# One signal of TensorE per expert step and per unit of values; the router's weights applied by VectorE to plainly gathered results

### Which function is being tuned?

```python
def ffn(x):                                   # router_w, gate_w, up_w, down_w
    probs = softmax(einsum('btd,de->bte', x, router_w))
    w, idx = top_k(probs, 2)
    w = w / sum(w)
    h = silu(einsum('btd,edf->ebtf', x, gate_w)) * einsum('btd,edf->ebtf', x, up_w)
    return einsum('ebtd,bte->btd', einsum('ebtf,efd->ebtd', h, down_w), combine(w, idx))

x = x + 0.5 * ffn(layernorm(x))
x = x + attention(layernorm(x))
x = x + 0.5 * ffn(layernorm(x))
```

### What does the change do?

Rows in the sorted buffer lose their 257th element, the router's weight: the second scatter of a row no longer waits for the first and for a rewrite of the weight, the evacuation of an expert's result becomes a plain copy, and VectorE multiplies by the weight when it adds a gathered result to `x`. Gathers of the first mixture write into four landing slots instead of adding into `x`, and their places in the order of the engines move. In the expert loop TensorE signals once, at the end of a step, in place of four times; the hidden transpose is now of tile s-2 and the down product of tile s-3, so a pool takes one step more. The value products signal once per unit (the last of up to four products) in place of each.

```diff
-            if n < q.nt:
-                nc.gpsimd.indirect_dma_start(out=xs[q.p][:], out_offset=place_of(q, 0, n), in_=rows_of(q)[:, n],
-                                             in_offset=None).then_inc(first_in[at % FR], 16)
-            if n >= SECOND:
-                t, was = n - SECOND, at - SECOND
-                pool.wait_ge(first_in[was % FR], 16 * (was // FR + 1))
-                nc.gpsimd.tensor_copy(rows_of(q)[:, t, D:D + 1], wgt[:, q.t0 + t:q.t0 + t + 1]).then_inc(second_set, 1)
-                pool.wait_ge(second_set, was + 1)
-                nc.gpsimd.indirect_dma_start(out=xs[q.p][:], out_offset=place_of(q, 1, t), in_=rows_of(q)[:, t],
-                                             in_offset=None).then_inc(scattered[q.p], 16)
+            nc.gpsimd.indirect_dma_start(out=xs[q.p][:], out_offset=place_of(q, k, t), in_=row(q, t),
+                                         in_offset=None).then_inc(scattered[q.p], 16)
...
-            if k == 1:
-                pool.wait_ge(acc_in[t], accumulated(0))
-            nc.gpsimd.indirect_dma_start(out=x[:, t // T, t % T], out_offset=None, in_=ys[q.p][:], in_offset=where,
-                                         compute_op=ALU.add).then_inc(acc_in[t], 16)
+            if j >= AR:
+                pool.wait_ge(res_done, j - AR + 1)
+            if j % (2 * T) == 0 and j >= 4 * T:
+                pool.wait_ge(proj_done, normed(j // (2 * T) - 1))
+            nc.gpsimd.indirect_dma_start(out=result_at(j), out_offset=None, in_=ys[q.p][:],
+                                         in_offset=where).then_inc(res_in[j % AR], 16)
...
-    GATHERS = {(0, 1): range(12, 16), (0, 2): range(16, 20), (0, 3): range(20, 26), (1, 1): range(26, 32)}
+    GATHERS = {(0, 1): range(12, 16), (0, 3): range(16, 20), (0, 4): range(20, 24), (1, 3): range(24, 28),
+               (1, 4): range(28, 32)}
...
+        def weighted_add(t, k, y):
+            return nc.vector.scalar_tensor_tensor(x[:, t // T, t % T], y, wgt[:, k, t:t + 1], x[:, t // T, t % T], ALU.mult,
+                                                  ALU.add)
+
+        def result(j):
+
+            t, k = pair(0, j)
+            dve.wait_ge(res_in[j % AR], 16 * (j // AR + 1))
+            if k == 1:
+                dve.wait_ge(res_done, j)
+            weighted_add(t, k, result_at(j)).then_inc(res_done, 1)
...
-            dve.wait_ge(y_ps, s + 1)
+            dve.wait_ge(step_done, stepped(s, 3))
...
-            nc.vector.tensor_scalar(yo(s), y_at(s), tile_at(q, s)[:, D:D + 1], None, ALU.mult).then_inc(y_evac, 1)
+            nc.vector.tensor_copy(yo(s), y_at(s)).then_inc(y_evac, 1)
...
-            if 12 <= i < 12 + T:
-                dve.wait_ge(acc_in[i - 12], accumulated(1))
-                norm_stats(stats, 0, i - 12, i - 12)
-            elif i == 16:
+            if 6 <= i < 6 + 2 * T:
+                result(i - 6)
+            if 14 <= i < 14 + T:
+                dve.wait_ge(res_done, T + i - 13)
+                norm_stats(stats, 0, i - 14, i - 14)
+            elif i == 18:
...
             for q, i, at in steps(n):
                 if has_tile(n, at):
-                    gate_up(q, at, e[at])
+                    ins = gate_up(q, at, e[at])
                 if has_tile(n, at + 2):
-                    tile_transposes(pool_of(at + 2), at + 2)
+                    ins = tile_transposes(pool_of(at + 2), at + 2)
                 if has_tile(n, at) and has_tile(n, at + 1):
                     load_expert(at + 1)
                 if has_tile(n, at - 2):
-                    down(q, at - 2, e[at - 2])
-                if has_tile(n, at - 1):
-                    h_transpose(at - 1)
+                    ins = h_transpose(at - 2)
+                if has_tile(n, at - 3):
+                    ins = down(q, at - 3, e[at - 3])
+                ins.then_inc(step_done, 1)
                 beside(q, i)
...
-            mm(o, v_at(g, 0)[:, keys], pT_at(tb, 1), False, j == i).then_inc(pv_done, 1)
+            ins = mm(o, v_at(g, 0)[:, keys], pT_at(tb, 1), False, j == i)
+            if j == i:
+                ins.then_inc(pv_done, 1)
```

### What did one profiled run look like?

The page is one execution under the profiler, slowest core; times in us unless marked ns, Lnnn a source line. Parts: engine busy times, 40 slices in busy tenths (PEclk is TensorE's granted clock), DMA queues, the critical chain, the costliest instruction groups (busy, mean ns, idle before and its releaser), DMA issues.

```text
span 902.9 us, 16817 instructions
## 1 busy us (share of the span) xinstructions
PE 804.8 (89%) x4840; PEld 681.4 (75%) x4840; DVE 653.4 (72%) x1592; ACT 574.5 (64%) x1536; POOL 453.3 (50%) x410
## 2 busy tenths in 40 slices
PE   3799899798999999999999999999898889899990
PEld 3677787587878788787888887878777667687880
DVE  5855565476887777788878878886878987656573
ACT  3355556576777777776778777678676556455550
POOL 1473505566585756753645546344443547103274
PEclk9999999998999999999999999999999989999995
DMA  9398942211010101100000000000000045347685
GB/s 299 109 306 269 275 146 88 65 19 19 7 18 14 24 1 19 19 1 1 1 1 1 1 1 1 1 2 2 7 1 1 1 151 177 114 146 209 182 254 179
DMA packets 52952, 70.73 MB, mean 78 GB/s; under 512 B 7552, under 2 KB 44672, under 8 KB 52480
## 3 DMA queue, kind: packets, MB, share of 16 engines
q1 hardware_dynamic: 40768, 47.61, 17.1%
q0 software_dynamic: 9216, 16.82, 7.6%
q10 hardware_dynamic: 2880, 5.24, 2.0%
HBM read 42.61 MB, written 27.03 MB: 77 GB/s over the span
## 4 chain that ended last, share of the span: by engine, by line
PE 50%; POOL 17%; issue 14%; DVE 9%; DMA 4%; ACT 4%; SPq 0%; ACTq 0%; DVEq 0%; POOLq 0%
PE ps L1637 42%; PE ps L1833 4%; POOL sb_x L1573 3%; POOL sb_ropeB L1582 3%; POOL sb_xf L1585 3%; POOL xs L1554 3%; POOL xs L1547 2%; PE ps L1691 2%; POOL sb_wF L1593 2%; DMA sb_x<-ys,sb_pos 1%; DVE sb_x L1433 1%; PE ps L1654 1%; DVE sb_nmax L1406 1%; DVE sb_wF L1413 1%; PE ps L1705 1%
## 5 line engine op out<-in xcount | busy, mean ns | idle before, releaser
L1637 PE MATMUL ps<-sb_wF 128*128 128x512 f32 (+2 forms) x1056 | 279.7, 387 | 13.8 <-DVE sb_wF L1423 7.2
L1637 PEld LDWEIGHTS ps<-sb_wF 128*128 128x128 f32 x1056 | 170.5, 192 | 28.4 <-issue 6.9
L1582 POOL TENSOR_TENSOR sb_ropeB<-sb_ropeB,sb_sin 128x512 f32<-128x512 f32 x80 | 109.6, 1370 | 146.1 <-ACT sb_ropeB L951 146.1
L971 ACT ACTIVATE sb_prob<-ps,sb_nmax 128x128 f32<-128x128 f32 (+3 forms) x256 | 134.5, 527 | 63.5 <-DVE sb_nmax L1406 62.1
L1637 PE MATMUL ps<-sb_wF,sb_wA 128*128 128x512 f32 x576 | 155.9, 406 | 7.2 <-ACT sb_ropeB L951 5.9
L1406 DVE TENSOR_REDUCE sb_nmax<-ps 128x1 f32<-128x128 f32 (+3 forms) x256 | 121.9, 483 | 48.5 <-PE ps L1637 46.5
L1593 POOL TENSOR_TENSOR sb_wF<-sb_xf,sb_wF 128x384 fp32r<-128x384 f32 (+1 forms) x75 | 85.6, 1141 | 119.5 <-ACT sb_wF L963 119.5
L1433 DVE SCALAR_TENSOR_TENSOR sb_x<-ps,sb_rinv,sb_x 128x256 f32<-128x256 f32 x256 | 122.5, 479 | 19.6 <-PE ps L1637 11.1
L1413 DVE TENSOR_TENSOR sb_wF<-ps,sb_wF 128x512 fp32r<-128x512 f32 x160 | 109.3, 683 | 32.2 <-ACT sb_wF L980 32.1
L1637 PE MATMUL ps<-sb_wA,sb_wF 128*128 128x256 f32 x768 | 117.4, 290 | 11.8 <-DVE sb_x L1433 11.5
L1637 PEld LDWEIGHTS ps<-sb_wA,sb_wF 128*128 128x128 f32 x768 | 108.4, 193 | 21.8 <-issue 14.1
(11 more groups left out here) (200 smaller groups left out, 1327.0 us busy)
## 6 DMA issues: line engine op xcount, KB each, us to landing
ys<-sb_wA_raw SPq DMA_DIRECT2D x124, 128.0 KB
sb_wF_raw<-xs SPq DMA_DIRECT2D x44, 128.5 KB, 3.1
sb_wA_raw<-xs SPq DMA_DIRECT2D x44, 128.5 KB, 2.5
sb_work<-xs SPq DMA_DIRECT2D x36, 128.5 KB, 2.9
sb_wA_raw<-in_wattn ACTq DMA_DIRECT2D x18, 256.0 KB, 4.7
sb_wF_raw<-in_wgu SPq DMA_DIRECT2D x4, 768.0 KB, 10.4
sb_wF_raw<-in_wdn SPq DMA_DIRECT2D x4, 768.0 KB, 17.1
sb_wA_raw<-in_wgu SPq DMA_DIRECT2D x4, 768.0 KB
```

The lines of the kernel that those rows point to most:

```text
L971: nc.scalar.activation(prob[k % 2][:, h, 0:(i + 1) * P], ps[:, bank_of((k * G + h) % (UB * G)), 0:(i + 1) * P], ACT.Exp, bias=nmax[:, k % ...
L1582: nc.gpsimd.tensor_tensor(ropeB[:, slot], ropeB[:, slot], sin[:], ALU.mult).then_inc(rope_mul, 1)
L1637: return nc.tensor.matmul(out, lhsT, rhs, start=start, stop=stop)
```

### What were the times without the change?

| what | value |
|---|---|
| time, median of 3 runs | 904.84 us (903.5 to 908.07) |
| time of the profiled execution | 904.67 us |
| its span, first to last instruction | 902.9 us |
| TensorE matmul busy | 804.8 us (89%) |
| VectorE busy | 653.4 us (72%) |
| ScalarE busy | 574.5 us (64%) |
| GpSimd busy | 453.3 us (50%) |
| mean granted TensorE clock | 0.976 |
| chain that ended last, by engine | PE 50%, POOL 17%, issue 14%, DVE 9% |

### What was expected?

The prediction took TensorE to bound the kernel where the change acts. Its terms, 2.5 + 1 + 1.5 + 2.5 + 1 - 2, made 6.5 us less: 898.5 us, range 887 to 907 us.

### Faster or slower?

Change in run time: +0.83%.

The changed kernel takes 912.77 us (median) against 904.88 us: 1.0083 times the time before, 95% interval 1.0064 to 1.0102. It is slower by 7.9 us where 6.5 us less was forecast. One timed execution of the changed kernel fell into a slower state (1022.8 us at a mean granted clock of 0.754), and the ratio leaves it out.

A forecast was written before the change was run, and what follows sets the result against it.

The forecast's parts named there:

- the opposite step: Expert loop: TensorE bounds the step, so three signals fewer give back 0.02 us a step over 124 steps, 2.5 us.
- The value products: Attention: fewer signals from the value products give back 1 us, a guess.
- fewer signals, same waits: Value products in attention: fewer signals counted as 1 us gained, with no longer wait counted against it.
- One more step for each drain: End of each expert loop: the added step of the drains costs 1 us.
- The drain of the first mixture: End of the first expert loop: its added step is part of the 1 us counted as cost for the drains.
- the later normalised batch: A normalised batch that comes later costs 1 us.
- the added multiply-adds of VectorE: VectorE: 32 added multiply-adds fall where TensorE is the busier engine and cost nothing.
- Scatters, gathers and the stall for gathered rows: Shorter wait for sorted rows 1.5 us, plain gathers at the start of attention 2.5 us, expert loop's longest stall 1 us, all gains.
- TensorE's wait for sorted rows: Pool 1: twenty-four rewrites of 0.19 us leave GpSimd, clearing most of TensorE's 1.6 us wait, 1.5 us gained.
- The longest stall on the evacuation: Expert loop: the 4.0 us stall, where VectorE stood for gathered rows and evacuated late, gives back 1 us.
- the way to 909 us: Expert loop: VectorE blocks on the first result, holding the loop some 8 us, not 4; expert steps gain nothing.

### Why was the prediction wrong?

**The main cause.** The changed kernel is slower because of the single signal at the end of an expert step. With the four signals put back, and nothing changed but the waits on them, it took 904.0 us in place of 912.8: 8.7 us less, more than the whole loss of 7.9 us. The prediction took the opposite step: TensorE fills the loop by itself, so fewer signals give back a little, 0.02 us a step or 2.5 us. Both halves of that failed.

- TensorE did not set the step before. Its step of 1.47 us was a loop over the one bank for results: evacuation by VectorE 0.48 us, 0.26 us until the weight load of the next down product, 0.74 us from there to the next evacuation. The prediction read the step off the timeline of TensorE alone, where the products, whose ends are modelled, seem to touch. With the evacuation turned into a plain copy of 0.42 us, alone in the kernel before (the router's weights are left out of the results by this), every free step of the second mixture, one without a long stop, fell to 1.41 or 1.42 us and the time to 901.6 us, 3.1 us less. The change contains this gain, and the prediction had no term for it.
- The signals' worth was not their own cost but when their readers start. The transposed hidden rows leave their one bank through a copy on ScalarE, and the next hidden transpose waits for that copy. With a signal of its own the copy can start while TensorE goes on; with one signal for the step it starts at the step's end and behind the Silu: 0.14 us behind it, 0.26 us for the copy, 0.16 us until the weight load of the next hidden transpose and 0.96 us to the next Silu make 1.52 us, the free step's median; its mean is 1.553. With only the copy moved ahead of the Silu, still with one signal, the median fell to 1.42 us. That kernel's time fell by only 3.1 us, to 909.7: the mechanism in the step is shown, the full price of the single signal through this one wait is not.
- The Trainium skill, "TensorE: Matmul & The Clock Gate", section "The cost: per-tile semaphore tail", lets the increments of packed tiles serialise at about 26 ns each and advises a single increment on the last. This trace shows no such gain for the loop: its free step has a median of 1.41 us with four signals and of 1.42 us with one and the copy moved ahead. In both the evacuation's loop sets the step, so a smaller saving on TensorE would not show in it.

**The value products.** Forecast as 1 us gained; one signal per unit costs 3.0 us. With one signal for each product put back alone the kernel took 909.8 us in place of 912.8. The step that failed is "fewer signals, same waits": a coarser signal also made ScalarE's copy wait for up to four products, in the last group for products that stand behind the transposes it copies. TensorE stopped for 2.52 us (0.95 us with the signals back), and part of the stretch ran at a lower granted clock (0.89 over 15 us, 1.00 with the signals back).

**One more step for each drain.** Forecast at 1 us. From the last gate product to the last evacuation the profile shows 6.1 us (880.26 to 886.33) where it was 4.5 (877.24 to 881.75): 1.6 us at the end of the second mixture, right in kind and mis-sized. The drain of the first mixture, the later normalised batch (1 us) and the added multiply-adds of VectorE (nothing) stand alone in no run.

**Scatters, gathers and the stall for gathered rows.** Forecast as 5 us together. TensorE's wait for sorted rows fell from 1.6 to 0.5 us: the last scatter of pool 1 starts at 72.3 us in place of 75.3. The prediction counted twenty-four weight rewrites ahead of it; the trace of before has sixteen in the first mixture, twelve of them between the scatters of pool 1. The longest stall on the evacuation, 4.0 us before, is 1.4 us, so the way to 909 us that the prediction named, a stall of some 8 us behind the first gathered result, did not come; that its time lies nearer to the measured one is luck. With the four signals back the stall was 3.0 us with the same scatters and gathers, so its length also hangs on when the loop gets there. With the expert loop of before put back and all else of the change kept, the kernel took 898.7 us, 6.0 us less than before. Of that, 3.1 us are the plain evacuation by the run with it alone, and the values' signal stands in it with its 3.0 us of loss; if the parts add up, scatters, gathers and weights on VectorE gave some 6 us. No run had them alone.

**The order.** That the hidden transpose now precedes the down product is no cause: done alone in the kernel before it gave 905.5 us (ratio 1.0011, 0.9994 to 1.0028), undone alone in the changed kernel 913.9 us.

**What stays open.** The kernel with four signals at 904.0 us is still 5.4 us slower than the one with the whole old loop. The two differ in the lag of one more step and in the order of work on TensorE, ScalarE and VectorE. In the profiled executions the last evacuation comes 5.9 us after the last gate product, against 4.3, and the second mixture takes 98.7 us between its first and last gate product, against 95.5. Three steps there took 2.19, 3.13 and 1.93 us in place of 1.41, 3.0 us together; in the longest TensorE waited 1.0 us for sorted rows, and VectorE 1.8 us for a gathered one. Whether the lag brings these waits about was not tried.

### What carries over to other kernels?

Before a signal is taken away, write down for each of its readers which buffer the reader frees and who waits for that buffer: with one buffer, the reader's start is part of a loop, and where that loop binds a later signal lengthens the step. Take the times round such a loop from the trace: the reader's time, the hand-over, the producer's time until the reader starts again. They always add up to the step; what hints at the binding loop is a hand-over as short as it is ever seen (0.25 us here where the evacuation bound, 0.36 us where it did not), and only a run that shortens one part shows it, however busy the producing engine looks. Two parts were shortened here: 0.06 us off an evacuation took 0.06 us off the free step, and a copy moved ahead by 0.14 us took 0.10 us off its median, where the next loop bound.

### What did the runs show of the hardware that was not expected?

The same evacuation of 128x256 float32 out of PSUM takes VectorE 0.48 us as a product with a value per row and 0.42 us as a plain copy.

In the changed kernel the weighted adds of gathered results are not all alike. Both groups have the same shape; the first ran beside the expert loops, the second in attention, beside GpSimd's rotary products (duration min/median/max in ns):

```profile
L1217 DVE SCALAR_TENSOR_TENSOR sb_x<-sb_wF_raw,sb_wgt,sb_x x40: 475/479/486, 98.8 to 901.2; 128x256 f32<-128x256 f32 x40
L1217 DVE SCALAR_TENSOR_TENSOR sb_x<-sb_work,sb_wgt,sb_x x24: 451/746/1509, 183.4 to 480.4; 128x256 f32<-128x256 f32 x24
```

The second group has a median of 0.746 us and reaches 1.509, against 0.479. The adds of attention results, which read one operand from PSUM, stay at 465 to 487 ns in the same kernel. The Trainium skill, "SBUF — State Buffer", section "Who interferes with whom", says that a VectorE instruction with two SBUF inputs contends with a GpSimd instruction that reads SBUF; these rows agree with it, but no run here took GpSimd's work away to show it.
